# A token sum as two wide additions on GpSimd, and Wo's remainders in two halves

### What is the reference?

```python
x = x + _L0_gnn_ref(_layernorm(x), adj, W, a)      # x: (8, 1024, 128)
x = x + _L0_ffn_ref(_layernorm(x), ...)

def _L0_ffn_ref(x, Wr, br, W1, ..., W2, ..., Wo, bo):
    feat = jnp.mean(x, axis=0)                      # mean over the 8 batches
    w = jax.nn.softmax(feat @ Wr + br, axis=-1)     # routing, 8 experts
    h = relu(bn1(einsum('bfd,edh->bfeh', x, W1) + b1))
    h = relu(bn2(einsum('bfeh,ehk->bfek', h, W2) + b2))
    y = einsum('bfeh,ehd->bfed', h, Wo) + bo
    return einsum('bfed,fe->bfd', y, w)
```

### What does the change do?

The sum of batches 0 to 5 becomes two additions of two batches each, with a result of two batches side by side, and TensorE accumulates both of its halves by transposes. The subtraction that makes `wo_lo` is split into halves, one ahead of the last normalisation and one behind it; the readers' waits follow.

```diff
-        xn2_sum = sb("xn2_sum", [P, D])
+        xn2_sum = sb("xn2_sum", [P, 2, D])
...
-            for b in range(1, B - 2):
-                await_xn2(pool, b)
-                if b >= 2:
-                    pool.wait_ge(xsum_ready, b - 1)
-                tt(xn2_sum[:], xn2[:, 0] if b == 1 else xn2_sum[:], xn2[:, b], ALU.add).then_inc(xsum_ready, 1)
+            await_xn2(pool, 3)
+            tt(xn2_sum[:], xn2[:, 0:2], xn2[:, 2:4], ALU.add).then_inc(xsum_ready, 1)
+            await_xn2(pool, 5)
+            pool.wait_ge(xsum_ready, 1)
+            tt(xn2_sum[:], xn2_sum[:], xn2[:, 4:6], ALU.add).then_inc(xsum_ready, 1)
             weights_lo(1)
             second_weights_lo(0)
             rstd2(3)
             pool.wait_ge(shift_T_psum_read, 1)
             tt(shift_T[:], shift_T[:], bo_T, ALU.add).then_inc(shift_T_ready, 1)
-            pool.wait_ge(wo_lo_ready, 1)
+            pool.wait_ge(wo_lo_ready, 2)
             second_weights_lo(1)
...
-            def last_weights_lo():
+            def last_weights_lo(part):
                 dve.wait_ge(wo_hi_ready, 1)
-                v.tensor_tensor(wo_lo[:], w_raw[:, 2], wo_hi[:].bitcast(F32), ALU.subtract).then_inc(wo_lo_ready, 1)
+                v.tensor_tensor(wo_lo[:, half(part)], w_raw[:, 2, half(part)], wo_hi[:, half(part)].bitcast(F32),
+                                ALU.subtract).then_inc(wo_lo_ready, 1)
...
             x1_variance(3)
+            last_weights_lo(0)
             normalise(3)
-            last_weights_lo()
+            last_weights_lo(1)
             tokens_lo(3)
...
-                pe.wait_ge(xsum_ready, B - 3)
-                mm(meanT_ps, xn2_sum[:], ident[:], start=True, stop=False, is_transpose=True)
+                pe.wait_ge(xsum_ready, 2)
+                for i in range(2):
+                    mm(meanT_ps, xn2_sum[:, i], ident[:], start=(i == 0), stop=False, is_transpose=True)
...
-                pe.wait_ge(wo_lo_ready, 1)
+                pe.wait_ge(wo_lo_ready, 1 if e < E // 2 else 2)
```

### What does the profiler show before the change?

The page is one execution under the profiler, slowest core; times in us unless marked ns, Lnnn a source line. Parts: engine busy times, 40 slices in busy tenths (PEclk is TensorE's granted clock), DMA queues, the critical chain, the costliest instruction groups (busy, mean ns, idle before and its releaser), DMA issues.

```text
span 95.0 us, 1879 instructions; the slowest of 8 cores (94.3 to 95.0 us)
## 1 busy us (share of the span) xinstructions
PE 87.0 (92%) x539; PEld 72.9 (77%) x543; DVE 78.2 (82%) x290; ACT 74.0 (78%) x132; POOL 51.5 (54%) x75
## 2 busy tenths in 40 slices
PE   3997599998999999999899998989999999999980
PEld 3996399997988979999689954768587688677750
DVE  0369959999999999999577543889899987999990
ACT  5033789999989999999977887699989587698400
POOL 4379894999899889899999896500000000000000
PEclk9999999999999999999999999999999999999999
DMA  2999999999999970000000000000000000000023
GB/s 37 250 264 328 348 317 302 305 264 321 316 345 269 328 272 10 0 0 0 0 7 0 0 0 0 0 0 0 0 7 0 0 0 0 7 0 0 0 110 110
DMA packets 3322, 10.73 MB, mean 113 GB/s; under 512 B 368, under 2 KB 624, under 8 KB 3312
## 3 DMA queue, kind: packets, MB, share of 16 engines
q1 hardware_dynamic: 3312, 10.62, 36.0%
HBM read 10.09 MB, written 0.52 MB: 112 GB/s over the span
## 4 chain that ended last, share of the span: by engine, by line
DVE 38%; PE 27%; POOL 15%; DMA 8%; issue 4%; ACT 4%; SPq 1%; POOLq 0%; DVEq 0%; ACTq 0%
DVE y_out L654 10%; DMA adj_t<-adj 8%; DVE n_stats L648 8%; DVE score L677 7%; POOL xs L384 4%; POOL xn_sum L457 4%; PE bank L1033 3%; POOL w_lo L412 3%; PE bank L1047 2%; PE bank L1044 2%; PE bank L1045 2%; PE bank L1030 2%; PE bank L1031 2%; PE bank L1008 2%; POOL bn_s L441 2%
## 5 line engine op out<-in xcount | busy, mean ns | idle before, releaser
L958 PE MATMUL bank<-probsT,xs 128*128 128x128 f32 x128 | 16.1, 279 | 0.8 <-ACT probsT L469 0.8
L958 PEld LDWEIGHTS bank<-probsT,xs 128*128 128x128 f32 x128 | 15.0, 192 | 1.5 <-issue 1.4
L384 POOL TENSOR_TENSOR xs<-front_sb,n_rstd 128x1024 f32<-128x1024 f32 x8 | 15.3, 1909 | 0.0
L654 DVE CUSTOM_DVE_ANT_0 y_out<-front_sb,wr_b 128x128 f32<-128x128 f32 x64 | 14.5, 283 | 0.0
L362 POOL TENSOR_TENSOR n_rstd<-n_var,minus_half 128x8 f32<-128x8 f32 x8 | 14.1, 1768 | 0.7
L527 ACT ACTIVATE a<-bank,bn_t,bn_s 128x512 f32<-128x512 f32 x16 | 12.3, 771 | 2.7 <-PE bank L1010 2.6
L648 DVE BATCH_NORM_STATS2 n_stats<-front_sb 128x6 f32<-128x256 f32 x32 | 11.6, 410 | 0.8 <-DMA front_sb<-x_pairs 0.8
L477 ACT ACTIVATE mask<-adj_t,big 128x1024 bf16<-128x1024 int32 (+1 forms) x9 | 9.4, 1060 | 2.1 <-DMA adj_t<-adj 2.1
L677 DVE CUSTOM_DVE_ANT_0 score<-bank,slope_part 128x1024 f32<-128x1024 f32 x8 | 9.7, 1215 | 1.1 <-ACT slope_part L487 1.1
L487 ACT ACTIVATE slope_part<-bank,l_col 128x512 f32<-128x512 f32 x16 | 10.1, 689 | 0.1
L916 PE MATMUL bank<-ident,r_kept 128*128 128x128 f32 x64 | 9.5, 274 | 0.7 <-POOL r_kept L370 0.5
(11 more groups left out here) (137 smaller groups left out, 196.0 us busy)
## 6 DMA issues: line engine op xcount, KB each, us to landing
adj_t<-adj SPq DMA_DIRECT2D x8, 512.0 KB, 7.5
front_sb<-x_pairs SPq DMA_DIRECT2D x7, 512.0 KB, 8.7
w_raw<-weights SPq DMA_DIRECT2D x3, 512.0 KB, 7.7
front_sb<-front SPq DMA_DIRECT2D x1, 384.0 KB, 3.1
front_sb<-x_pairs SPq DMA_DIRECT2D x1, 256.0 KB, 4.5
out_T<-y_out SPq DMA_DIRECT2D x1, 256.0 KB, 2.0
out_T<-y_out SPq DMA_DIRECT2D x2, 128.0 KB, 1.9
```

What stands on the lines that cost most here:

```text
L384: tt(xs[:, b % XS_SLOTS].rearrange("p (t e) d -> p t e d", e=2), pair_view(x_t[:, b % X_SLOTS]), n_rstd[:, b % 3].rearrange("p (t e) -> p ...
L654: return v.tensor_tensor_reduce(products, pair_view(x_t[:, b % X_SLOTS])[:, t // 2, t % 2], weights, 1.0, 0.0, ALU.mult, ALU.add, out)
L958: last = mm(attT_ps, xs[:, b % XS_SLOTS, t], probsT[:, b % 2, t * P:(t + 1) * P], start=(t == 0), stop=(t == T - 1))
```

### How long did it take before?

| what | us |
|---|---|
| median of three runs | 96.75 |
| the profiled execution, its own time | 96.85 |
| its span (slowest core; all cores 94.3 to 95.0) | 95.0 |
| TensorE, VectorE, ScalarE, GpSimd busy | 87.0, 78.2, 74.0, 51.5 |
| VectorE, scaling of W2 (L723), start and duration | 50.74, 1.60 |
| GpSimd, a remainder of 512 columns (L412), start and duration | 55.27, 1.27 |
| VectorE, the last pair of batches normalised (L711), start | 58.49 |
| TensorE, broadcast of the routing (L1138), start | 62.45 |
| GpSimd, last instruction's end | 61.58 |

### What was predicted before the run?

GpSimd was taken to bound the kernel where the change acts, with TensorE the floor behind it. TensorE passing on 0.4 to 0.6 us gave 96.75 - 0.5 = 96.25 us, range 95.95 to 96.65 us with 8 chances in 10.

### Faster or slower?

Change in run time: -0.82%.

The changed kernel is faster: the ratio to the kernel before is 0.9918, with a 95% interval of 0.9889 to 0.9946. On the 96.75 us of before that is 0.79 us less (0.52 to 1.07 us), or 95.96 us. Over 21 runs each, the medians were 96.75 us with the change (by chance the number that three runs gave before) and 97.38 us without. The ratio leaves out the slower executions, in which some cores had a lower granted clock, as cores 3 and 6 (0.982) had in the profiled execution of after, where I therefore read core 0 (0.998).

The account below looks back on a forecast made before the run.

Parts of the forecast that it names:

- The discount: From routing to the end: routing ready 0.6 to 0.7 us earlier, of which TensorE passes on 0.4 to 0.6 us.
- The halves help: On VectorE behind the last normalisation: only 0.69 us instead of 1.21 us of Wo's remainders stands there.
- The way to end slower: At the last root: collision ends it 0.3 us later, near 58.8 us; 97.0 us; slower by over 0.2%: 0.06.

### Why was the prediction right, and which term was too small?

The forecast was 96.25 us (95.95 to 96.65), 0.5 us faster. Measured was a ratio of 0.9918 (0.9889 to 0.9946), 0.79 us faster, or 95.96 us, with an interval of 0.52 to 1.07 us. Direction and main mechanism held, but the size was short by over a third: 95.96 us lies just inside the fast end of the range, and half of the interval lies beyond it.

The main cause: GpSimd's token sum became 1.07 us shorter (the next instruction started at 54.20 instead of 55.27 us), and what stood behind it moved forward: the reciprocal root of the last normalisation and, by way of the normalisation and Wo's remainders on VectorE, GpSimd's last remainders of W2, which then no longer fell on the subtraction of the largest logit. With the two wide additions alone, and Wo's remainders left whole, the kernel took 0.9917 (0.9881 to 0.9952) of the time before, all of the gain; with Wo's remainders in halves alone, and the five narrow additions of before, it took 1.0021 (0.9978 to 1.0063), none of it.

- *Each wide addition takes 0.7 us, the first one more while VectorE's scaling holds it, and the sum ends 1.3 us earlier.* It was 1.07 us. The first was held by VectorE's scaling of a weight matrix, as said, and took 1.72 us; the second ran beside VectorE's rounding of Wo (52.97 to 53.65 us) and took 1.14 us, which I had not counted. It cost nothing: GpSimd then sat idle for 0.30 us until the variance was there.
- *The root starts 0.8 us earlier, and the half remainder beside it may take some of that back, leaving 0.3 to 0.8 us.* It started 0.75 us earlier and took 1.09 instead of 0.72 us; 0.38 us were left at the normalisation. With the wide additions and Wo's remainders whole, the root took 0.71 us, and the normalisation came 0.78 us earlier.
- *TensorE reaches the transpose of the sum no earlier, and can only save its wait for the normalised tokens, 0.3 to 0.4 us.* The first layer's matmul behind the transposes started at 59.07 instead of 59.45 us: 0.38 us.
- *The subtraction of the largest logit, 0.65 us beside GpSimd's last remainders, is free of them, as they start about a microsecond earlier.* They started 0.91 us earlier (59.40 instead of 60.31 us), and it took 0.23 us. In the changed kernel with those remainders made to wait until the logits were there, it took 1.21 us, and the kernel 1.0008 (0.9965 to 1.0052) of the time before: the whole gain was gone.
- *Routing is ready 0.6 to 0.7 us earlier, and TensorE passes on 0.4 to 0.6 us of it.* This is the term that was mis-sized. The two gains stand one behind the other and add up: 0.37 us at the logits and 0.42 us at the subtraction make the 0.79 us by which the routing was ready earlier (61.61 instead of 62.40 us) and its broadcast started earlier. And TensorE passed on all of it: the last stores were issued 29.85 to 29.93 us behind the start of the broadcast on every core of all six profiled executions (before, the changed kernel twice, and three variants of it), and 0.85 us earlier than before on the core read; the 0.06 us beyond the 0.79 us are within that spread. The discount had no row behind it: in the 28 us from 62.00 us on, TensorE missed 0.46 us before the change, and 0.29 us of them were its wait ahead of the broadcast itself.
- *The halves help.* The prediction credited part of the gain to only 0.69 us of Wo's remainders standing behind the normalisation. Beside the wide additions they are worth about 0.05 us at the broadcast (5.80 to 5.82 us behind VectorE's eighth residual on the eight cores, with Wo's remainders whole 5.85 to 5.87 us), too little for the times to show: they free the logit's subtraction of the last 0.20 us (0.43 to 0.23 us), and lose most of that again by the 0.38 us that the first half costs the root, of which TensorE feels 0.17 us (its first-layer matmul starts 3.23 us behind that residual, with the remainders whole 3.06 us).
- *The way to end slower was a collision of the half remainder with the root.* The collision is real: it cost the root 0.38 us. But the root still ended 0.38 us earlier than before, and not 0.3 us later. Only with the five narrow additions of before was the feared case near: the half then met GpSimd's remainders first, took 1.52 us, and the normalisation came 0.44 us later than before, which ate the 0.42 us won at the logit.

On the mechanism: a VectorE subtraction with its inputs in SBUF and GpSimd's instruction beside it didn't share the time in any of these runs; the one that came later lasted until after the end of the earlier. GpSimd's remainders and VectorE's subtraction of the logit ended at 61.58 and 61.60 us before, at 60.69 and 60.71 us with the wide additions and Wo's remainders whole, and at 62.31 and 62.33 us with W2's last remainders made to wait for the logits. The Trainium skill, "SBUF — State Buffer", section "SBUF: two separate sides", says of the port pair that VectorE and GpSimd share that it is an exclusive lock, which goes for the whole instruction to whoever starts first, if VectorE's instruction works in a mode that takes two ports or has two inputs in SBUF. The traces agree on who is held: it was always the one under way that kept its duration.

### What carries over to other kernels?

Where one engine works through a queue of filler work, a step that the whole chip waits for sits behind that filler: shortening the filler is worth what the step moves, until another of its inputs (here the variance) comes last. A tiny instruction of VectorE can last as long as the rest of the GpSimd instruction that it meets (here 1.21 us instead of 0.23 us), so look at where long GpSimd work falls on the short serial chain, and put it ahead of that chain. And where the trace shows the engine behind the point that moves busy without gaps (here TensorE, 27.54 of 28 us), count the gain in full.

### What did the runs show of the hardware?

- A VectorE subtraction of 8 columns took 0.23, 0.43, 0.65 or 1.21 us; when it came, GpSimd's remainders of 1.27 us had 0.09, 0.41, 0.63 and 1.19 us to go. Each time that it was held, it ended 0.02 us behind GpSimd.
- Not every VectorE instruction is held so. Before, the scaling of the logits out of PSUM (0.17 us at 60.55 us) and the search for the largest (0.16 us at 60.75 us) ran in the middle of the same GpSimd instruction (60.31 to 61.58 us) and took no longer than in the kernel whose remainders were made to wait, where GpSimd stood idle until 61.03 us (0.17 us at 60.73 us and 0.16 us at 60.93 us). Nor was a VectorE subtraction held that has one of its inputs in PSUM: after the change it took 0.42 us (`xT_lo`, 59.77 us) inside GpSimd's remainders (59.40 to 60.67 us), and as long beside an idle GpSimd (60.32 us, in the kernel whose remainders were made to wait). The Trainium skill, "VectorE: DVE Perf Modes", section "The perf-mode tier table", has a double rate for `tensor_scalar` on float32 in SBUF and only the single one for `tensor_reduce`; if the double rate is such a mode of two ports, that fits that the logit's subtraction, a `tensor_scalar`, was held and the search for the largest wasn't. Not every `tensor_scalar` is held, though: before, two of one column each (0.22 us together at 56.66 us) ran unheld beside GpSimd's remainders (56.50 to 57.79 us).
- A GpSimd root of two columns, 0.71 us by itself, took 1.09 us beside a VectorE subtraction that had started 0.17 us earlier and had 0.51 us to go. So a hold cost 0.38 us, 0.13 us less than the rest of the other instruction. The same difference shows in the opposite order: with Wo's remainders in halves and the narrow additions, VectorE's half met 0.97 us of GpSimd's remainders (57.34 to 58.31 us) and took 0.84 us longer (1.52 instead of 0.68 us).
